# A recurrent four-layer model on one core: state-space scans and quantised feed-forward in one stage, choice of experts in smaller pieces

**Trace summary.** How to read it: one execution, slowest core, us unless ns; L and a number is a source line. 1 busy time by engine, 2 the same in 40 slices (tenths; PEclk the granted TensorE clock), 3 DMA queues, 4 the chain that set the end, 5 groups by cost and what they waited for, 6 DMA issues and landing times. The chain is left out here.

```text
span 2031.0 us, 42496 instructions
## 1 busy us (share of the span) xinstructions
PE 1868.9 (92%) x17397; PEld 1336.9 (66%) x17397; DVE 1403.2 (69%) x2045; ACT 1214.2 (60%) x2385; POOL 792.2 (39%) x506
## 2 busy tenths in 40 slices
PE   7999999996998778799999999996799999979998
PEld 5888774454897557566666667674566666646665
DVE  3343346766998973587878787873699999975555
ACT  4444445675543675466767666764599999962222
POOL 2111115552000660034444444444788888830000
PEclk9999999997999988799999999997799999989999
DMA  3110000000000002000000000000100000005442
GB/s 84 29 28 23 23 15 1 1 1 0 1 1 10 1 1 66 14 2 1 2 2 2 2 2 2 2 2 1 37 2 2 2 2 2 2 9 124 95 95 58
DMA packets 34465, 37.90 MB, mean 19 GB/s; under 512 B 7680, under 2 KB 22688, under 8 KB 34272
## 3 DMA queue, kind: packets, MB, share of 16 engines
q1 hardware_dynamic: 34272, 35.17, 6.8%
HBM read 32.61 MB, written 2.56 MB: 17 GB/s over the span
## 5 line engine op out<-in xcount | busy, mean ns | idle before, releaser
L2317 POOL TENSOR_TENSOR b_lg<-b_lg,b_decay 128x2048 f32<-128x2048 f32 x64 | 291.3, 4552 | 47.6 <-DVE b_lg L2238 47.5
L1947 POOL TENSOR_TENSOR gl_AT<-gl_AT 128x768 f32<-128x768 f32 x64 | 130.3, 2036 | 298.8 <-DVE gl_AT L1892 298.8
L2199 ACT ACTIVATE b_lg<-b_lg,b_nm 128x256 f32<-128x256 f32 x512 | 217.6, 502 | 6.9 <-DVE b_nm L2243 6.9
L2238 DVE TENSOR_SCALAR b_lg<-ps 128x2048 f32<-128x2048 f32 x64 | 146.7, 2291 | 37.9 <-PE ps L2101 36.7
L2118 PE MATMUL ps<-eye,b_lg 128*128 128x128 f32 x1024 | 141.1, 281 | 17.5 <-ACT b_lg L2199 13.3
L2243 DVE TENSOR_REDUCE b_nm<-b_lg 128x8 f32<-128x2048 f32 x64 | 145.7, 2276 | 1.7 <-POOL b_lg L2317 1.5
L2118 PEld LDWEIGHTS ps<-eye,b_lg 128*128 128x128 f32 x1024 | 113.7, 143 | 50.2 <-ACT b_lg L2199 22.9
L232 DVE TENSOR_TENSOR_SCAN m_g<-m_du,m_a 128x1028 f32<-128x1028 f32 x64 | 140.9, 2275 | 2.4 <-ACT m_a L204 1.3
L171 PE MATMUL ps<-m_diag,m_g 128*128 128x128 f32 x1024 | 128.9, 287 | 13.8 <-DVE m_g L232 11.2
L171 PEld LDWEIGHTS ps<-m_diag,m_g 128*128 128x128 f32 x1024 | 124.0, 201 | 21.2 <-DVE m_g L232 19.8
L2432 ACT ACTIVATE x_a<-ps,x_b 128x512 f32<-128x512 f32 x72 | 49.5, 687 | 135.3 <-PE ps L2384 121.8
(11 more groups left out here) (388 smaller groups left out, 4622.4 us busy)
## 6 DMA issues: line engine op xcount, KB each, us to landing
x_gb<-gate_rows SPq DMA_DIRECT2D x14, 1024.0 KB, 9.8
l_w<-in_wl SPq DMA_DIRECT2D x12, 386.5 KB, 3.2
x_res<-in_x SPq DMA_DIRECT2D x8, 256.0 KB, 3.9
x_gb<-gate_rows SPq DMA_DIRECT2D x16, 128.0 KB, 2.9
out<-x_res SPq DMA_DIRECT2D x8, 256.0 KB, 2.3
x_w<-in_x_w SPq DMA_DIRECT2D x3, 576.0 KB, 4.7
l_spread<-kw_rows SPq DMA_DIRECT2D x12, 64.0 KB
l_spread<-kw_rows SPq DMA_DIRECT2D x12, 48.0 KB
```

Of the source, the lines that this page charges most:

```text
L1947: nc.gpsimd.tensor_tensor(A[:, 0], A[:, 0], A[:, 1], ALU.add).then_inc(s_sum, 1)
L2199: ins = nc.scalar.activation(lg[:, s % LG, k // 2, k % 2], lg[:, s % LG, k // 2, k % 2], ACT.Exp, bias=nm[:, s % LG, k:k + 1])
L2238: nc.vector.tensor_scalar(lg[:, s % LG].rearrange("p g t k -> p (g t k)"), ps[:, 0:4].rearrange("p g k -> p (g k)"), -CLAMP, CLAMP, ALU.ma ...
L2317: nc.gpsimd.tensor_tensor(lg[:, s % LG].rearrange("p g t k -> p g (t k)"), lg[:, s % LG].rearrange("p g t k -> p g (t k)"), decay[:].rearr ...
```

**Old kernel.**

- median of 3 runs: 2035.57 us (2034.03 to 2036.34)
- the profiled execution: 2032.82 us, span of its trace 2031.0 us
- mean granted TensorE clock: 0.963 of full speed
- busy, share of the span: PE 92%, PEld 66%, DVE 69%, ACT 60%, POOL 39%

**Reference program.**

```python
def _L1_attn_ref(u, A_log, B_p, C_p, D_p, W_dt, b_dt):       # 16 states for each channel
    dt = jnp.clip(jnp.exp(jnp.einsum('blh,gh->blg', u, W_dt) + b_dt), 0.001, 0.02)
    A = -jnp.exp(A_log)
    Z = jnp.einsum('blh,hn->blhn', dt, A)
    A_bar = jnp.exp(Z)
    Bu = jnp.expm1(Z) / A * B_p * u[..., None]
    def step(x, inputs):
        a_t, bu_t, u_t = inputs
        x = x * a_t + bu_t
        return (x, jnp.einsum('bhn,hn->bh', x, C_p) + D_p * u_t)
    ...

def fp4_quant_dequant(x):                                    # blocks of 16 values
    scale = jnp.maximum(jnp.max(jnp.abs(xb), axis=-1, keepdims=True) / 6.0, 1e-12)
    idx = jnp.searchsorted(_MID, jnp.abs(xb / scale))
    return (_GRID[idx] * jnp.sign(xb / scale) * scale).reshape(shape)

def _L1_ffn_ref(x, w_gate, w_up, w_down):                    # 128 -> 352 -> 128
    h = jax.nn.silu(fp4_linear(x, w_gate)) * fp4_linear(x, w_up)
    return fp4_linear(h, w_down)
    ...
    s = _L1_attn_ref(xn, ...)
    g = _silu(_L1_ffn_ref(xn, ...))
    x = x + s * g
    xn = _layernorm(x, axis=-1)
    ...
        scores = jax.nn.sigmoid(logits)                      # last layer
        _, topk_idx = jax.lax.top_k(biased, TOP_K)
```

**Patch.** The state-space stage and the feed-forward stage become one. In each of 16 steps of 256 tokens, four scans of the state-space unit stand between the pieces of the feed-forward on every engine. The rounding moves from two VectorE operations to three GpSimd operations. The time steps of the first unit are computed at the end of the first layer. The sums over the states keep one pair of PSUM banks where they had two, and the down projection and the transposes of the normalised stream share the banks of the transposed product. The results of the feed-forward wait in four buffers for the sums of the states, so the residuals come in pairs one to three steps after a unit's end. ScalarE changes its function table twice in each step. In the last layer the choice of experts is cut into smaller pieces over more steps, and the sigmoid is computed on ScalarE by Exp, Ln and Exp in place of a sum and a reciprocal on VectorE. The core of the diff, with the lines that carry over cut:

```diff
-    def state_space(m):
...
+                pe.wait_ge(s_par, ONE + 48)
+                for k in range(2):
+                    mm = nc.tensor.matmul(ps[:, 4 + k], m["wdt"][:], xn_T[:, 512 * k:512 * k + 512], start=True, stop=True)
+                mm.then_inc(p_dt, 1)
...
                 quant_scales(NCH - 1)
+                dve.wait_ge(a_dt, ONE + 1)
+                nc.vector.tensor_scalar(m["dt"][:, 0], m["dt"][:, 0], 0.001, 0.02, ALU.max, ALU.min).then_inc(d_dt, 1)
                 quant_round(NCH - 1)
...
                 quant_T(NCH - 2, 1)
+                act.wait_ge(p_dt, ONE + 1)
+                nc.scalar.activation(m["dt"][:, 0], ps[:, 4:6].rearrange("p b t -> p (b t)"), ACT.Exp, bias=m["cols"][:, 0:1]).then_inc(a_dt, 1)
                 quant_steps(NCH - 1)
...
-    def fp4_ffn(xqT, wgu_T, wd_T, loads):
+    def state_space_and_fp4(m, xqT, wgu_T, wd_T, loads):
...
+        residual_at = [4 * (n // 4) + 5 + (n % 4) // 2 - (n >= 12) for n in range(B)]
+        moments_at = [residual_at[2 * k + 1] + 1 for k in range(B // 2)]
+        SLOTS = moments_at[-1] + 3
+        norms = lambda j, lag: [k for k in range(B // 2) if moments_at[k] + lag == j]
...
+                def sum_states(r):
+                    u, k = r // NS_, r % NS_
+                    y = ps[:, Y:Y + 2].rearrange("p b (t c) -> p (b t) c", t=4)
+                    if k == 0 and u >= 1:
+                        pe.wait_ge(s_yt, ONE + u)
+                    pe.wait_ge(s_g, ONE + r + 1)
+                    for t in range(8):
+                        b, half = t // 2, P * (t % 2)
+                        mm = nc.tensor.matmul(y[:, t], g[:, r % NH, b, 1 + half:1 + half + P], diag[:, k], start=(k == 0 and t % 4 == 0), stop=False)
+                    mm.then_inc(s_y, 1)
+                    if k == NS_ - 1:
+                        for t in range(8):
+                            mm = nc.tensor.matmul(y[:, t], xn_T[:, U * u + P * t:U * u + P * t + P], diag[:, NS_], start=False, stop=(t % 4 == 3))
...
+                gate_up(0)
                 pe.wait_ge(s_z, ONE + 1)
-                gate_up(0)
-                for n in range(B + LAST):
...
+                turned_norms = 0
+                for j in range(SLOTS):
+                    for k in norms(j, 2):
+                        normal_T(k, min(max(j - 2, 0), B))
+                        turned_norms = k + 1
+                    if j % 4 == 2 and j // 4 + 1 < NU:
+                        steps_of(j // 4 + 1)
+                    if 4 * j < NR:
+                        sum_states(4 * j)
+                    if j + 1 < B:
+                        gate_up(j + 1)
+                    if 4 * j < NR:
+                        sum_states(4 * j + 1)
+                    if 0 <= j - 2 < B:
+                        turn(j - 2, turned_norms)
+                    if 4 * j < NR:
+                        sum_states(4 * j + 2)
+                    if 0 <= j - 2 < B:
+                        down(j - 2)
+                    if 4 * j < NR:
+                        sum_states(4 * j + 3)
...
+                def decay(r):
+                    u, k = r // NS_, r % NS_
+                    if k == 0 and u >= 1:
+                        act.wait_ge(s_dt, ONE + u)
+                    if r >= NA:
+                        act.wait_ge(s_g, ONE + r - NA + 1)
+                    nc.scalar.activation(a[:, r % NA, :, 1:W], dt[:, u % 2].rearrange("p (b t) -> p b t", b=S), ACT.Exp,
...
+                act.wait_ge(s_pad, ONE + 1)
+                decay(0)
+                decay(1)
+                first_of_batch(0)
                 gate(0)
-                for n in range(B + LAST):
...
+                nc.scalar.preload_act_table_set(LOG_EXP)
+                for j in range(SLOTS):
+                    for k in norms(j, 1):
+                        deviations(k)
+                    for r in (4 * j + 2, 4 * j + 3):
+                        if r < NR:
+                            decay(r)
+                    if 0 <= j - 1 < B:
+                        steps(j - 1)
+                    if j % 4 == 0 and 1 <= j // 4 <= NU:
+                        put(j // 4 - 1)
+                    if j % 4 == 2 and j // 4 + 1 < NU:
+                        step_exp(j // 4 + 1)
+                        first_of_batch(j // 4 + 1)
+                    for k in norms(j, 2):
+                        normal_T(k)
+                    for r in (4 * j + 4, 4 * j + 5):
+                        if r < NR:
+                            decay(r)
+                    for k in norms(j, 1):
+                        normal(k)
+                    if 0 <= j - 2 < B:
+                        turned(j - 2)
+                    if j + 1 < B:
+                        gate(j + 1)
+                    if 0 <= j - 2 < B:
+                        result(j - 2)
+                    if j + 1 < B or 0 <= j - 2 < B:
+                        nc.scalar.preload_act_table_set(LOG_EXP)
...
+                def scan(r):
+                    u, k = r // NS_, r % NS_
+                    if k == 0:
+                        dve.wait_ge(s_du0, ONE + u + 1)
+                        dve.wait_ge(s_du, ONE + u + 1)
+                    dve.wait_ge(s_at, ONE + r + 1)
+                    if r >= NH:
+                        dve.wait_ge(s_y, ONE + r - NH + 1)
+                    nc.vector.tensor_tensor_scan(g[:, r % NH].rearrange("p b t -> p (b t)"), du[:, u % 2].rearrange("p b t -> p (b t)"),
+                                                 a[:, r % NA].rearrange("p b t -> p (b t)"), 0.0, ALU.add, ALU.mult).then_inc(s_g, 1)
...
-                def rounding(n):
-                    v = flat(unit[:, n % 2])
-                    dve.wait_ge(s_step, ONE + n + 1)
-                    nc.vector.scalar_tensor_tensor(out=v, in0=step[:], scalar=FLOOR, in1=v, op0=ALU.max, op1=ALU.add).then_inc(s_round, 1)
-                    dve.wait_ge(s_round, ONE + 2 * n + 1)
-                    nc.vector.scalar_tensor_tensor(out=v, in0=step[:], scalar=FLOOR, in1=v, op0=ALU.max, op1=ALU.subtract).then_inc(s_round, 1)
...
+                rise(0)
...
+                for j in range(SLOTS):
+                    busy = 4 * j < NR
+                    if busy:
+                        scan(4 * j)
+                    if j < B:
+                        product(j)
+                    if busy:
+                        scan(4 * j + 1)
+                    if j < B:
+                        scales(j)
+                    for k in norms(j, 1):
+                        shift(k)
+                    if busy:
+                        scan(4 * j + 2)
+                    for k in norms(j, 0):
+                        moments(k)
+                    if j % 4 == 2 and j // 4 + 1 < NU:
+                        clip(j // 4 + 1)
+                    if busy:
+                        scan(4 * j + 3)
+                    if j % 4 == 3 and j // 4 + 1 < NU:
+                        rise(j // 4 + 1)
...
+                def rounding(n):
+                    v = flat(unit[:, n % 2])
+                    pool.wait_ge(s_step, ONE + n + 1)
+                    nc.gpsimd.tensor_scalar(step[:], step[:], 3.0e38, FLOOR, ALU.min, ALU.max).then_inc(s_cut, 1)
+                    pool.wait_ge(s_cut, ONE + n + 1)
+                    nc.gpsimd.tensor_tensor(v, step[:], v, ALU.add).then_inc(s_up, 1)
+                    pool.wait_ge(s_up, ONE + n + 1)
+                    nc.gpsimd.tensor_tensor(v, step[:], v, ALU.subtract).then_inc(s_round, 1)
...
+                for j in range(SLOTS):
+                    if 0 <= j - 1 < B:
+                        rounding(j - 1)
+                        to_scale(j - 1)
+                    for n in range(B):
+                        if residual_at[n] == j:
+                            residual(n)
+                    if j < B:
+                        to_units(j)
...
-        state_space(m)
-        fp4_ffn(xqT, wgu_T, wd_T, [(win[:], d["a2"]), (we[:], d["We"]), (cmask[:], d["cmask"]), (rank[:], d["rank"]), (eb[:], d["r_bias"])])
+        state_space_and_fp4(m, xqT, wgu_T, wd_T, [(win[:], d["a2"]), (we[:], d["We"]), (cmask[:], d["cmask"]), (rank[:], d["rank"]), (eb[:], d["r_bias"])])
...
+                    if s == NS + 1:
+                        nc.scalar.activation(sg[:], by_tile, ACT.Exp, scale=-1.0).then_inc(s_sig, 1)
+                        act.wait_ge(s_sig, ONE + 1)
+                        nc.scalar.activation(sg[:], sg[:], ACT.Ln, bias=1.0).then_inc(s_sig, 1)
                     if s == NS + 2:
-                        nc.scalar.activation(sg[:], by_tile, ACT.Exp, scale=-1.0).then_inc(s_sig, 1)
+                        act.wait_ge(s_sig, ONE + 2)
+                        nc.scalar.activation(sg[:], sg[:], ACT.Exp, scale=-1.0).then_inc(s_sig, 1)
...
+                def chosen_sigmoids():
                     ch.settle()
-                    first_largest(ch, bi[:], NX, rank, top[:], hot2[:], tmp[:])
-
-                def sigmoids():
```

(134 more changed lines are left out.)

98 lines of the change are left out of this document (47 added, 51 removed).

**Forecast.** VectorE's scans and GpSimd's operations excluding each other bound the merged step: 16 x 16.5 + 3 + 14 = 281 us, 3 us less. Another 6 us from the choice of experts gave -9 us: 2026 us, 8 in 10 between 1994 and 2054.

**After the run.** New time over old: 1.0029, so close to no change.

The changed kernel takes 2039.73 us (median of 12 runs, 2036.10 to 2044.75) where the kernel before takes 2034.42 us (12 runs). The ratio is 1.0029, with a 95% interval of 1.0020 to 1.0037: 5 us slower. The profiled execution took 2039.73 us with a span of 2038.0 us; that is 7.0 us more than the span before. The kernel before was run again beside the experiments, with a median of 2031.39 us, and of 2030.86 us beside the last one; so times of different series are compared by their ratios to the kernel before.

A forecast was written before the change was run, and what follows sets the result against it.

The forecast's parts named there:

- steps of 16.5 us: Merged stage: each of 16 steps takes about 16.5 us, where engines alone would need 14 to 15 us.
- 3 us ahead: Start of the merged stage: 3 us added to the 16 steps in the sum of 281 us.
- 14 us behind: End of the merged stage: 14 us added after the 16 steps in the sum of 281 us.
- 6 us from the choice of experts: Choice of experts: losing its 3.35 us reciprocal and some TensorE idle time saves another 6 us.
- The exclusion: Merged steps: VectorE's 9.1 us of scans and GpSimd's 6 to 8 us cannot run at the same time.
- a scan that shares freely: Merged steps: scans run beside GpSimd's operations without excluding each other, kernel about 1996 us; no separate chance given.

**Why the prediction was wrong.**

The forecast was 2026 us, 9 us faster, from three terms: steps of 16.5 us in the merged stage with 3 us ahead and 14 us behind (281 us against 284), and 6 us from the choice of experts. Measured were 2039.73 us against 2034.42, 5 us slower (ratio 1.0029, 1.0020 to 1.0037). The step that failed is the 14 us behind the last scan, which measured 31.2 us, and the next stage, which the forecast left out, took 6.0 us more. The merging gained nothing inside the steps to pay for this, because GpSimd's reads and VectorE's scans exclude each other; that much the forecast had. The runs below are compared by their ratios to runs of the kernel before beside them, whose medians were 2031.39 us and, for the extra matmuls, 2030.86 us.

- **The steps were right.** I expected VectorE's scans and GpSimd's operations to exclude each other and put a step at 16.5 us. The first scan starts at 489.96 us and the last ends at 749.25 us: 259.3 us, 16.2 us for each of 16 steps. The start is 2.6 us.
- **The exclusion is shown.** With GpSimd's three rounding operations replaced by fills of the same length that read nothing, the kernel took 2011.09 us (ratio 0.9908); with the scaling operations replaced too, 1994.81 us (0.982), the mean scan came back from 2.80 us to 2.33 us, and a step took 13.4 us. The stretch of the scans fell from 261.9 to 217.2 us, so 45 us of it are lost to GpSimd's reads. That is the main cause of the measured outcome: without these reads the whole change makes the kernel 37 us faster than before, and the exclusion takes all of it. The 1994.81 us are close to the 1996 us that the forecast gave for a scan that shares freely. The Trainium skill (SBUF — State Buffer, "Who interferes with whom") says that a VectorE instruction with two SBUF inputs contends with a GpSimd instruction that reads SBUF, not with one that only writes it. The scans agree: 2801 ns beside reads, 2328 ns beside fills.
- **One part of the exclusion I had not counted.** VectorE's two small operations on the block scales, 128x44 elements with one SBUF input, went from 357 and 194 ns to 983 and 865 ns, 20.7 us over 16 steps or 1.3 us in each, while the reciprocal between them kept its 428 ns. Beside the fills the first still took 740 ns. The step came out at 16.2 us all the same, which is in part luck, as the sum lacked this; how these waits and those of the scans balance was not measured apart. The same section of that page lists tensor_scalar among the operations that can take the port pair when their operands meet its conditions, and does not list the reciprocal; the two numbers agree with it.
- **The end was the failed term.** I put 14 us behind the last scan and gave no row for it, although the old end was there to read: before the change 23.4 us pass from the last division by the scales to the next stage. After the change the end took 31.2 us, 17 us more than I had put. By the order of time it is two parts. For 5.5 us behind the last scan GpSimd is still at the tokens ahead, since the exclusion has made it late (with the fills the last division starts 1.1 and 0.1 us behind the last scan); from the last division on, the same chain of rounding, transposes, down projection, result, residual and normalisation takes 25.7 us, so the merging did not shorten it. The runs bear out the first part: with the rounding back on VectorE the end was 27.7 us, with the fills 27.4 and 27.3 us, some 4 us less. With extra matmuls that kept the granted clock at 0.94 in place of 0.74 it was 27.9 us, so the clock costs some 3 us in the chain. In the trace the last transposes also start 3.5 us later than their tokens are ready, behind a copy that shares their PSUM banks; no run tests this apart.
- **A term was missing: the next stage.** The causal attention, which the change does not touch, took 6.0 us more (89.2 us against 83.2 from its start to the next stage's first products). TensorE was granted 0.50 and 0.72 of full speed in the first 10 and next 20 us of the attention, against 0.72 and 1.00 before. With the extra matmuls in the end the clock was 1.00 there, the attention took 80.8 us, and the kernel 2029.24 us (ratio 0.9987), some 8 us less: the clock is shown as the reason, and filling TensorE's idle time in the end is what lifted it. Why the low clock lasted some 20 us of the attention here and 5 to 6 us before, where the end was sparse too (0.69), is open; a shorter end alone, with the rounding back on VectorE, left the attention at 89.0 us.
- **The choice of experts was right in kind, a little small.** The trace of the changed kernel shows 16.4 us for 22.4; alone, without the merged stage, it took the kernel to 2027.03 us, 4 us less than before (ratio 0.9981).

In the two profiled executions the parts add up: the first layer's end +0.9, the merged stage +8.6 (293.1 against 284.5), the attention +6.0, the choice -6.0, and -2.5 in the rest that nothing explains and that is as large as the spread between runs: +7.0 us.

Moving the rounding to GpSimd cost some 4 us. With the rounding put back on VectorE the kernel took 2032.90 us (ratio 1.0010): VectorE then rounds for 28 us, but its scans wait 19.5 us less and its two small operations 20 us less, and the end is 3.5 us shorter. These gains hardly shorten the steps (257.9 us for 261.9), as VectorE then stands idle in them for 16.2 us ahead of the first rounding operation, which waits for ScalarE.

**What to carry to other kernels.**

Before work is moved to GpSimd to run beside VectorE, add up the times of VectorE's operations with two SBUF operands and of GpSimd's reads as if they ran on one engine; here that sum gave 16.5 us for a step that measured 16.2 us, and that took 13.4 us where GpSimd's quantisation read nothing. When stages are merged, take the end of the old stage from the trace as the least that the new end will be, unless a row shows why it should shrink: here 23.4 us of the old chain became 25.7 us, with 5.5 us ahead of it. A sparse end can also leave TensorE's clock low for the stage behind it, so the next stage's first 30 us belong to the price; here that was 6.0 us.

**What the runs showed of the hardware that was not expected.**

A stage that was not changed ran 6.0 us longer because of the granted clock that it inherited: 0.50 for its first 10 us although TensorE was busy for 8.61 of them. 42 matmuls without use made the whole kernel some 8 us faster (ratio 0.9987 where the changed kernel has 1.0029). And an operation on 44 elements for each partition can wait as long as a large one: 983 ns for 357, where a reciprocal on the same tile kept its 428 ns.
